# Attention banks that trade roles, first masks ahead of the normalisation, and experts' loads spread over twelve steps

### What does this kernel compute?

```python
x = L0_attn_inputs                                   # [4, 1024, 256]
# attention block (input layer-normalised once outside, once inside)
phi_q, phi_k = relu(q) + 1e-3, relu(k) + 1e-3        # 16 heads of 16
kv  = cumsum(einsum('bshm,bshd->bshmd', phi_k, v), axis=1)
num = einsum('bshm,bshmd->bshd', phi_q, kv)
den = einsum('bshm,bshm->bsh', phi_q, cumsum(phi_k, axis=1))
a   = einsum('bshd,hdD->bsD', num / den[..., None], wo) + layer_normed_input
y   = gelu(layer_norm(a) @ w1 + b1) @ w2 + b2        # hidden size 1024
x   = x + _layernorm(a + y)
# mixture of experts
h      = _layernorm(x)
logits = h @ gate_w                                  # 8 experts
top_id, score = argmax(logits), sigmoid(max(logits))
shared = silu(h @ sh_gate) * (h @ sh_up) @ sh_down   # inner size 512
routed = silu(h*score @ rt_gate[top_id]) * (h*score @ rt_up[top_id]) @ rt_down[top_id]
out    = x + _layernorm(shared + routed)
```

### What was edited?

Five edits. The two attention banks trade roles from step to step (`chunk_bank`), so that W2 accumulates in the bank of chunk 0 and waits for that chunk's copy. VectorE masks the first two score blocks before `end_h`, the normalisation of the sum that closes the MLP. The experts' loads become two down projections a step in shared steps 2 to 5, and gate and up of one expert a step in steps 6 to 13, in place of one whole expert a step in steps 2 to 9. State 0 is loaded into a tile of its own ahead of the queue's part of step 16, and state 2, which takes the place it had, right behind that part.

```diff
+        x3_0 = at("x3_0", [P, KC, STEP], 70 * KB)
         x3_1 = at("x3_1", [P, KC, STEP], 72 * KB)
...
+        def chunk_bank(par, u):
+
+            return (X, Y)[(par + u) % 2]
...
-            def expert_load(e):
-                dst = ew[:, bass.ds(e, 1), :].rearrange("p a n -> p (a n)")
-                for d, w in zip(parts(dst), (rtg, rtu, rtd)):
-                    sp.dma_start(d, w[bass.ds(e, 1)].rearrange("a (c p) n -> p (a c) n", p=P)).then_inc(s_["ex_w"], 16)
+            def expert_down(e):
+                sp.dma_start(parts(ew[:, e, :])[2],
+                             rtd[e:e + 1].rearrange("a (c p) n -> p (a c) n", p=P)).then_inc(s_["ex_w"], 16)
+
+            def expert_gate_up(e):
+                for d, w in zip(parts(ew[:, e, :]), (rtg, rtu)):
+                    sp.dma_start(d, w[e:e + 1].rearrange("a (c p) n -> p (a c) n", p=P)).then_inc(s_["ex_w"], 16)
...
-            step(NS, NS // 2, 0, False, True, True, False)
...
-            sp.wait_ge(p_["xt_s"][0], 16 * (NS // 2))
-            sp.wait_ge(s_["pe_log"], NS - 1)
-            sh_load(0, 0)
             sp.wait_ge(s_["pe_sc"], 4 * NS)
-            sp.wait_ge(p_["xt_s"][1], 16 * (NS // 2 - 1))
+            for par in range(2):
+                sp.wait_ge(p_["xt_s"][par], 16 * (NS // 2 - 1))
+            sp.dma_start(x3_0[:, :, :].rearrange("p a n -> p (a n)"),
+                         xt_d[0:1].rearrange("a p n -> p (a n)")).then_inc(p_["sld"][0], 16)
             sp.dma_start(x3_1[:, :, :].rearrange("p a n -> p (a n)"),
...
+            step(NS, NS // 2, 0, False, True, True, False)
+            sp.wait_ge(p_["xt_s"][0], 16 * (NS // 2))
+            sp.wait_ge(s_["pe_log"], NS - 1)
+            sh_load(2, 0)
             step(NS + 1, NS // 2, 1, False, False, True, False)
...
-            hold(sp, s_["sx_lo"], 1)
-            sh_load(2, 0)
...
-                if s == E:
+                if s == 2:
                     sp.wait_ge(s_["w_lo"], 8)
-                if 2 <= s < 2 + E:
-                    expert_load(s - 2)
+                if 2 <= s < 2 + E // 2:
+                    expert_down(2 * (s - 2))
+                    expert_down(2 * (s - 2) + 1)
+                elif 2 + E // 2 <= s < 2 + E // 2 + E:
+                    expert_gate_up(s - 2 - E // 2)
                 sh_store(s, par)
...
                     if late(k, 1):
                         act.wait_ge(s_["pe_otr"], 2 * k)
-                    nc.scalar.activation(ot[u][:, :, :].rearrange("p a n -> p (a n)"), (Y, X)[u][:, :],
+                    nc.scalar.activation(ot[u][:, :, :].rearrange("p a n -> p (a n)"), chunk_bank(par, u)[:, :],
                                          ACT.Copy).then_inc(s_["o_done"], 1)
...
-                    x3_hi(0, 0, 0)
+                    x3_hi(0, 0, 0, x3_0)
...
-                c.did(nc.vector.tensor_tensor(x3[:, :, :], two(X), x2b[par][:, :, :], ALU.add))
+                c.did(nc.vector.tensor_tensor(x3[:, :, :], two(chunk_bank(par, 1)), x2b[par][:, :, :], ALU.add))
...
-                    x3_lo(0, 0)
+                    x3_lo(0, 0, x3_0)
+                if f:
+                    mask(k, 0)
+                    mask(k, 1)
                 if b:
                     cb = end_h(k - 2)
...
-                if f:
-                    mask(k, 0)
-                    mask(k, 1)
                 def keep_logits():
...
-            def carried(k, u, b):
-
-                o = (Y, X)[u]
+            def carried(k, par, u, b):
+
+                o = chunk_bank(par, u)
...
                 if late(k, 1):
-                    pe.wait_ge(s_["o_done"], 2 * k - 1 + u)
+                    pe.wait_ge(s_["o_done"], 2 * k - u)
...
-            def w2_part(u, blocks):
+            def w2_part(par, u, blocks):
                 for n in blocks:
-                    ins = mm3(two(X)[:, u, :], both(ht, n, tok(u)), both(w2_p, n, every), n == 0, n == MLP // P - 1)
+                    ins = mm3(two(chunk_bank(par, 0))[:, u, :], both(ht, n, tok(u)), both(w2_p, n, every), n == 0, n == MLP // P - 1)
                 return ins
...
                 if m:
                     if f:
-                        pe.wait_ge(s_["o_done"], 2 * k + 2)
+                        pe.wait_ge(s_["o_done"], 2 * k + 1)
```

More of the change, by code:

```diff
@@ L1250, in carried, with attend @@
                        tile(qt, g, u), start=(q == 0), stop=False, skip_group_check=True)
-            def attend(k, i):
+            def attend(k, par, i):
                 for j in (2 * i, 2 * i + 1):
                     u, q = divmod(j, 4)
-                    o = (Y, X)[u]
+                    o = chunk_bank(par, u)
                     pe.wait_ge(s_["masks"], 8 * k + j + 1)
@@ L1302, in w1_part, with w2_first @@
                 ins.then_inc(s_["pe_w1"], 1)
-            def w2_first(k, blocks):
+            def w2_first(k, par, blocks):
                 for n in blocks:
                     pe.wait_ge(s_["htl_done"], 4 * (k - 1) + n // 2 + 1)
-                    w2_part(0, (n,))
-            def w2_part(u, blocks):
+                    w2_part(par, 0, (n,))
+            def w2_part(par, u, blocks):
                 for n in blocks:
-                    ins = mm3(two(X)[:, u, :], both(ht, n, tok(u)), both(w2_p, n, every), n == 0, n == MLP // P - 1)
+                    ins = mm3(two(chunk_bank(par, 0))[:, u, :], both(ht, n, tok(u)), both(w2_p, n, every), n == 0, n == MLP // P - 1)
                 return ins
@@ L1366, in step @@
                 if f and b:
-                    w2_part(1, range(TAIL, MLP // P)).then_inc(s_["pe_w2"], 1)
+                    w2_part(1 - par, 1, range(TAIL, MLP // P)).then_inc(s_["pe_w2"], 1)
                 if f:
@@ L1375, in step @@
                     update(k, 0, b)
-                    carried(k, 0, b)
+                    carried(k, par, 0, b)
                 if m:
@@ L1400, in step @@
                     score(k, 1)
-                    attend(k, 0)
+                    attend(k, par, 0)
                     update(k, 1, b)
                     score(k, 2)
-                    attend(k, 1)
-                    carried(k, 1, b)
+                    attend(k, par, 1)
+                    carried(k, par, 1, b)
                     score(k, 3)
-                    attend(k, 2)
+                    attend(k, par, 2)
                     otr(k, 0, m)
-                    attend(k, 3)
+                    attend(k, par, 3)
                 def logits():
@@ L1426, in step @@
                     if f:
-                        pe.wait_ge(s_["o_done"], 2 * k + 2)
+                        pe.wait_ge(s_["o_done"], 2 * k + 1)
                     if not late(k, 2):
                         pe.wait_ge(s_["w_lo"], 6)
-                    w2_first(k, range(4 if f else 8))
+                    w2_first(k, par, range(4 if f else 8))
                 if f and b:
@@ L1436, in step @@
                     if f:
-                        w2_first(k, range(4, 8))
+                        w2_first(k, par, range(4, 8))
                     else:
-                        w2_part(1, range(TAIL))
+                        w2_part(par, 1, range(TAIL))
                 if f and b:
```

### What did one profiled run look like?

The page is one execution under the profiler, slowest core; times in us unless marked ns, Lnnn a source line. Parts: engine busy times, 40 slices in busy tenths (PEclk is TensorE's granted clock), DMA queues, the critical chain, the costliest instruction groups (busy, mean ns, idle before and its releaser), DMA issues.

```text
span 961.7 us, 19644 instructions
## 1 busy us (share of the span) xinstructions
PE 899.7 (94%) x6708; PEld 739.3 (77%) x6709; DVE 584.3 (61%) x1371; ACT 318.9 (33%) x636; POOL 358.5 (37%) x447
## 2 busy tenths in 40 slices
PE   6899999999999999999999689988999999999995
PEld 4688977987798789878988689988995666666663
DVE  5667778777777777777777446425424555555554
ACT  3344333424442434244334324425431111111110
POOL 2123324133423332332333300752005666666653
PEclk9999999999999999999999889999999999999999
DMA  6111412322131313132212134799213322333321
GB/s 178 39 40 34 121 46 40 72 57 64 33 76 46 74 33 76 44 69 40 64 47 45 43 100 132 149 165 310 79 45 93 89 87 88 89 89 92 88 76 40
DMA packets 67708, 76.72 MB, mean 80 GB/s; under 512 B 9873, under 2 KB 53586, under 8 KB 67666
## 3 DMA queue, kind: packets, MB, share of 16 engines
q1 hardware_dynamic: 59106, 55.37, 23.6%
q0 software_dynamic: 7984, 20.53, 7.4%
q10 hardware_dynamic: 576, 0.26, 0.2%
HBM read 45.79 MB, written 21.96 MB: 70 GB/s over the span
## 4 chain that ended last, share of the span: by engine, by line
PE 73%; DVE 9%; issue 7%; DMA 4%; ACT 3%; POOL 2%; SPq 1%; DVEq 0%; ACTq 0%; POOLq 0%
PE bank L1529 14%; PE bank L1210 11%; PE bank L1212 10%; PE bank L1211 10%; PE bank L1546 7%; PE bank L1234 6%; PE bank L1259 4%; PE bank L1277 3%; PE bank L1249 3%; DMA x3t<-scratch_xt 2%; DVE st L837 2%; PE bank L1537 2%; PE bank L1285 2%; PE bank L1414 1%; ACT ot L628 1%
## 5 line engine op out<-in xcount | busy, mean ns | idle before, releaser
L1529 PE MATMUL bank<-ew,qt 128*128 x312 | 140.6, 594 | 0.8 <-ACT qt L699 0.6
L837 DVE TENSOR_TENSOR st<-bank,cs 128x512 f32<-128x512 f32 x128 | 82.4, 685 | 39.0 <-PE bank L1234 37.8
L1529 PEld LDWEIGHTS bank<-ew,qt 128*128 128x128 f32 x312 | 56.3, 191 | 57.2 <-issue 57.2
L1210 PE MATMUL bank<-w_hi,ht_hi 128*128 128x256 f32 x256 | 79.0, 308 | 10.7 <-ACT ot L628 10.7
L1210 PE MATMUL bank<-sx_hi,sgu_hi 128*128 128x256 f32 x256 | 75.4, 294 | 10.5 <-DVE act_x L1013 8.0
L452 POOL TENSOR_TENSOR ht_lo<-ht_x,ht_hi 128x512 fp32r<-128x512 f32 x64 | 80.7, 1294 | 1.2 <-ACT ht_hi L622 1.2
L1546 PEld LDWEIGHTS bank<-ew,st 128*128 128x128 f32 x312 | 59.3, 190 | 26.3 <-issue 20.3
L1210 PE MATMUL bank<-y2t_hi,w_hi 128*128 128x256 f32 x256 | 76.6, 299 | 1.3 <-DVE y2t_lo L878 1.2
L1546 PE MATMUL bank<-ew,st 128*128 x312 | 73.8, 380 | 1.9 <-DVE st L1143 1.9
L1211 PE MATMUL bank<-sx_hi,sgu_lo 128*128 128x256 f32 x256 | 74.6, 291 | 0.0
L1212 PE MATMUL bank<-sx_lo,sgu_hi 128*128 128x256 f32 x256 | 74.5, 291 | 0.0
(11 more groups left out here) (210 smaller groups left out, 2383.1 us busy)
## 6 DMA issues: line engine op xcount, KB each, us to landing
qx<-q_hl SPq DMA_DIRECT2D x124, 64.0 KB, 2.4
xin<-in_L_attn_inputs SPq DMA_DIRECT2D x16, 256.0 KB, 2.8
xr<-in_L_attn_inputs SPq DMA_DIRECT2D x16, 256.0 KB, 3.2
scratch_hy<-hh SPq DMA_DIRECT2D x16, 256.0 KB, 2.2
scratch_xn<-xm SPq DMA_DIRECT2D x16, 256.0 KB, 2.7
scratch_xt<-x3t SPq DMA_DIRECT2D x16, 256.0 KB, 3.2
scratch_hy<-xin SPq DMA_DIRECT2D x16, 256.0 KB, 3.2
ew<-in_L_ffn_rt_gate SPq DMA_DIRECT2D x8, 512.0 KB, 10.7
```

The lines of the kernel that those rows point to most:

```text
L837: nc.vector.tensor_tensor(st[j % 4][:, :, :], (S0, S1)[j % 2][:, :].rearrange("p (h n) -> p h n", h=G), causal.rearrange("p (a n) -> p a n ...
L1210: mm(dst, a[0], b[0], start=start, stop=False)
L1529: ins = mm(bank[2 * par + a][:, :], xst[par][:, c, :], w[:, c, :], start=(c == 0), stop=(c == KC - 1))
```

### How fast was the old version?

| | |
|---|---|
| median of 3 runs | 958.79 us (956.48 to 959.44) |
| profiled execution, its own time | 963.5 us |
| its span | 961.7 us |
| mean granted clock of TensorE | 0.982 |
| TensorE busy | 899.7 us, 94% of the span |
| VectorE busy | 584.3 us, 61% |
| ScalarE busy | 318.9 us, 33% |
| GpSimd busy | 358.5 us, 37% |
| chain that ended last | PE 73%, DVE 9%, issue 7%, DMA 4%, ACT 3% |

### What was expected?

The prediction took TensorE as the limit through the attention steps, with VectorE taking over once the banks alternate. Its terms, 1.5 + 5.5 + 2.8 + 7 = 16.8 us, gave 942 us, range 932 to 951 us.

### Did it help?

The kernel now needs 0.76% less time.

| | before | after |
|---|---|---|
| median, 7 runs each | 957.73 us (956.48 to 960.44) | 952.37 us (950.61 to 954.22) |
| span of the profiled execution | 961.7 us | 952.2 us |
| mean granted clock of TensorE | 0.982 | 0.983 |

The ratio of after to before is 0.9924, 95% interval 0.9903 to 0.9944: the kernel is faster, by 0.56% to 0.97%. That is about 7 us by the ratio, and 5.4 us between the medians, of the 16.8 us that were forecast; the time lies just above the range. The two profiled executions are 9.5 us apart: that of the kernel before took 963.5 us, more than any of the seven runs in the table, so shares that are read from the two traces add up to more than the medians show.

What follows compares the result with a forecast made beforehand.

Steps and rivals of the forecast that it cites:

- 1.5 us from the banks: Attention steps: W2 no longer waits for the second chunk's copy, but VectorE becomes the limit; about 0.1 us a step kept.
- 5.5 us from the masks: Attention steps: masks start 0.66 us sooner, removing TensorE's 0.39 us wait and moving VectorE's tail up, over 14 steps.
- The third: Shared experts: third state's load issued some 20 us earlier, removing waits of 1.86 and probably 0.97 us; 2.8 us.
- The fourth: Shared experts, 630 to 660 us: loads at 1 MB a step, not 1.5 MB, regain 7 of about 8 us.
- The rival that was named: Down projections first fill DMA queues, two state loads stall TensorE about 8 us each, masks delay normalisation: 967 us; slower 0.03.
- The early first state: Shared experts' start: saves nothing, since its low half is queued behind VectorE's residual sum and statistics.

### Why was the prediction wrong?

The forecast was 942 us, range 932 to 951, against a measured 952.37 us. It was the sum of four gains. The first two, 1.5 us from the banks and 5.5 us from the masks, came to 6.2 us together in the traces, but by another way than the one forecast, so that their sum came out near is luck. The third, 2.8 us at the start of the shared stage, came to about 3.3 us. The fourth, 7 us from the experts' loads, was taken back whole. These shares are read from one execution of each kernel, and that of the kernel before was a long one: they add up to 9.5 us, where the medians differ by 5.4 us.

**Main cause.** The kernel became faster because the attention steps end 6.2 us earlier and the start of the shared stage lost two waits; it fell short of the forecast because about 8 us were lost to one new wait. The spread of the experts' loads did away with the late state load, and the wait behind it was then the routing table. VectorE turns the table into row indices at a fixed place in its program, behind shared step 9. After the change it stood there for 13.11 us until the table had been scattered to memory and read back, and TensorE idled 6.88 us and then ran at a lower clock (0.58 granted over the next 5 us). The cost shows best on one chip: with no expert's load issued until the table had been scattered, VectorE stood 4.19 us in place of 13.24 us in the changed kernel, TensorE had no wait in the shared steps, and it came from the first matmul of the shared expert to the last in 141.9 us in place of 150.2 us, 8.4 us less. With VectorE's index arithmetic moved two shared steps later and nothing else altered, the kernel took 944.41 us, the shared stage 143.0 us in place of 151.5 us, and TensorE had no wait in the shared steps either. That run was on another chip, on which the changed kernel itself did not run, and the table came back near 650 us there, so it does not show alone what the move is worth. Its time is 2.4 us from the forecast, but that confirms nothing: the kernel before took 965.22 us on that chip, so the gain there was 20.8 us and not 16.8 us.

**The step that failed** is the one on the experts' loads: 7 us back, with the loads said to end before the routed tiles, "which nothing else touches". The table's scatter was thought of, but only as something that fills the queues and delays the state loads; that VectorE waits in program order for what the scatter leads to was not. The term itself was not too large. With the indices moved, putting the whole-expert loads back cost 11.7 us (956.13 against 944.41 us on one chip). With the indices in their old place it cost nothing that shows (952.44 us, ratio to before 0.9891, against 0.9924 for the change, the intervals overlapping), though these two were not run on one chip. The trace before held the sign: VectorE waited there only 1.92 us for the table, which came back at 664 us, while the whole stage was being held up by the late state. Here a wait that short, right behind the stall that was to be removed, was the next limit. The rival that was named, two state loads that stall TensorE for 8 us each, did not come: after the change no state took longer than 11.8 us to land, and past the start of the shared stage TensorE waited for none.

**Why the table was late.** With no expert's load in flight during the scatter, its read-back was issued 5.8 us after the last scatter, against 15.6 and 17.1 us in two executions of the change, the first of them on the same chip. So the experts' loads, issued by SyncE, delay GpSimd's small writes here. The Trainium skill, page "DMA: Bandwidth & Descriptors", section "Issuing engines are not separate DMA queues", states that DMAs started from the scalar, sync or gpsimd engine run on the same 16 DMA engines and interleave whichever engine started them. The trace agrees by those numbers. In the run without loads during the scatter the time did not fall, 951.71 us, as the last expert's loads, issued from 698 us on, now held up the routed tiles by 5.75 us.

**Alternating banks.** The forecast was that TensorE's 10.7 us of waiting for ScalarE's copy of the second chunk would go and that VectorE's tail up to av, the last normalised chunk, would take over, so that 0.1 us a step, 1.5 us, would stay. The mechanism was right and the size was still too large: with the banks alone two steps take 65.50 us against 65.49 us, and the kernel's ratio was 0.998 (0.9959 to 1.0002). In place of the waits for the copy stand 4.3 us for av and 4.5 us for the normed sum, of which 1.9 us were there before.

**Masks ahead of the normalisation.** Forecast: 5.5 us, as 0.39 us that TensorE waits for the masks in each of 14 steps. The attention steps did gain 6.2 us, but not there. A step of the loop is shorter by 0.13 us only. The 0.39 us wait went, but VectorE has the same work to do up to a step's second pair of masks, in whichever order: in a step from the middle of the loop that pair ends 12.99 us after the start of VectorE's row for the key features before and 12.84 us after, and TensorE now waited for it, 0.55 us, one score later. Half of the gain, 3.0 us, came in the very first step, where the masks had stood behind a weight split and the input's normalisation, and TensorE had waited 2.01 us and then ran at a lower clock. The prediction read a step from the middle of the loop and gave the first one no term. The end gave 1.5 us: from the last key features to the shared stage 57.35 us (506.47 to 563.82) before, 55.87 us (501.73 to 557.60) after; the loads of the first states moved there too, so this part is not shown to be the masks'.

**The shared stage's beginning.** TensorE's waits of 1.86 and 0.97 us early in this stage were forecast to go with the earlier load of the third state, and from 557.6 to 653.6 us TensorE no longer waits; it ran 537 matmuls in the stage's first 66.2 us in place of 509. The early first state was forecast to save nothing: the 2.50 us wait for its low half is there before and after.

### What carries over to other kernels?

When a stall is to be removed, go along each engine's program through the stretch that moves up, and ask for each wait in it when its data land; a wait of 1 or 2 us behind the stall can show that something else comes just as late, as the 1.92 us did here. An instruction that waits for a long chain through memory belongs as late in an in-order program as its users allow: standing at it too early cost about 8 us here. A wait read in one step of a loop is not yet a price for all of them: put the same row of two steps side by side before and after, and look at the first and last steps apart.

### What did the runs show of the hardware that was not expected?

- The 32 scatters of 128 small rows each are issued about every 1.3 us in every run, but their landing depends on the other traffic: the read-back followed the last one by 5.8 us without expert loads beside them, and by 10.5 to 17.1 us with them, in seven executions of six kernels.
- On one chip the kernel before took 7.5 us longer, and the kernel with the banks alone, whose state loads were late too, spread over 13.6 us in ten runs (957.00 to 970.55 us); the one without a wait in the shared steps spread over 1.9 us there in four runs (943.91 to 945.79 us). That the late loads are the reason is not shown.
- TensorE's idle time costs more than itself. After 6.88 us of it the granted clock was 0.58 from 660 to 665 us, near the lower of its two levels (1.2 of 2.4 GHz), and it was 1.00 in the next 5 us. The Trainium skill, page "TensorE: Matmul & The Clock Gate", Part 1, states that an idle array falls to 1.2 GHz and comes back under work; the trace agrees, with a matmul row of 0.58 us behind that idle time, where the same row behind the 2.50 us wait at the stage's start took 0.39 us.
